# A gated recurrence with attention behind it: q and k projected inside the recurrence, v during attention

## The diff under test

x is loaded by tiles of four steps and turned by TensorE (x_transposes) instead of VectorE. The residual x1 is formed in turned layout (x1T) from hT. Every four steps TensorE forms the sum of squares and projects q and k of these 128 tokens in one fp32 product each, VectorE scales by the token's rms and adds a shift computed once (s_tok), ScalarE squares, VectorE sums per head, GpSimd takes the power -0.5 and norms, TensorE turns. v is projected in the attention's pipeline from x times the gain, its scale (rms_b) is applied by ScalarE, and its rms gets there through a small DMA to DRAM and back. The share of the shift in v is added to the result as cT, and TensorE adds the residual (x1c times the identity) into the output projection. The PSUM banks of the gates are no longer doubled, the scores have four banks instead of two times two, the bias is loaded three times and split in place, and the filler matmuls (keep_open) are gone. In the diff, of which the core is shown, helpers of the layout (slot, tile_of, tile_by_t, heads, flat) only form views.

```diff
+            def rms_to_batches(q):
+                sp.wait_ge(g_rms, q + 1)
+                sp.dma_start(rms_by_tile[q], rms[:, q:q + 1]).then_inc(d_rms, 16)
+                sp.wait_ge(d_rms, 16 * (q + 1))
+                for b in range(BT):
+                    sp.dma_start(rms_b[32 * b + G * q:32 * b + G * q + G, :], rms_by_batch[q, b],
+                                 allow_slow_non_contiguous=True).then_inc(d_rmsb, 16)
...
+            def token_rms(q):
+                pool.wait_ge(v_ms, q + 1)
+                pool.tensor_tensor(rms[:, q:q + 1], ms[:, q:q + 1], half[:, 0:1], ALU.pow).then_inc(g_rms, 1)
+
+            def gained_by_batch(q):
+                pool.wait_ge(v_xg, q + 1)
+                pool.tensor_copy(tile_by_t(xg, q), xg_t[:, :, :, :]).then_inc(g_xg, 1)
+
+            def with_shift(q):
+                pool.wait_ge(v_x1, min(G * q + G + 2, T))
+                pool.wait_ge(v_qk, 1)
+                pool.tensor_tensor(tile_by_t(x1c, q), tile_of(x1T, q), cT[:, :, :].unsqueeze(2).broadcast_to([P, A, G, B]),
+                                   ALU.add).then_inc(g_x1c, 1)
+
+            def head_rms(q):
+                pool.wait_ge(v_ms2, q + 1)
+                pool.wait_ge(g_qkn, q + 1)
+                pool.tensor_tensor(qkr[:, :], qkms[:, :], half[:, :], ALU.pow).then_inc(qk_r, 1)
+
+            def head_norm(q):
+                pool.wait_ge(qk_r, q + 1)
+                pool.wait_ge(p_t, q + 1)
+                pool.tensor_tensor(heads(qkn[:, :]), heads(qk[:, :]), qkr[:, :].unsqueeze(2).broadcast_to([P, 2 * HEADS, DH]),
+                                   ALU.mult).then_inc(g_qkn, 1)
+
+            for q in range(NQ - 1):
+                permuted(2, q + 1)
+                gained_by_batch(q)
+                token_rms(q)
+                with_shift(q)
+                if q >= 1:
+                    head_rms(q - 1)
+                    head_norm(q - 1)
+            gained_by_batch(NQ - 1)
+            token_rms(NQ - 1)
+            with_shift(NQ - 1)
...
+            def x_half(q, dst, t0, done):
+                act.wait_ge(p_xt, q + 1)
+                if G * q + t0 - 2 > 0:
+                    act.wait_ge(v_x1, G * q + t0 - 2)
+                act.activation(dst[:, :, :, :].rearrange("p a s b -> p a (s b)"), psX[:, :, B * t0:B * t0 + 2 * B],
+                               ACT.Copy).then_inc(done, 1)
+
+            def squares(q):
+                act.wait_ge(v_x1, G * q + G)
+                if q >= 1:
+                    act.wait_ge(p_ss, q)
+                act.activation(xsq[:, :, :], tile_of(x1T, q).rearrange("p a t b -> p a (t b)"), ACT.Square).then_inc(a_xsq, 1)
+
+            def qk_squares(q):
+                act.wait_ge(v_qk, q + 2)
+                if q >= 1:
+                    act.wait_ge(v_ss, q)
+                act.activation(sq[:, :], qk[:, :], ACT.Square).then_inc(a_sq, 1)
...
+                if s == 0:
+                    if k == 0:
+                        act.wait_ge(p_stok, 1)
+                        act.activation(s_tok[:, :], psT, ACT.Copy).then_inc(a_k, 4)
+                    if k >= 2:
+                        k_T(k - 2, 0)
+                if s == 1:
+                    x_half(k + 1, xB, 2, a_xb)
+                    if k >= 0:
+                        squares(k)
+                if s == 2:
+                    if k >= 2:
+                        k_T(k - 2, 1)
+                        q_T(k - 2)
+                if s == 3:
+                    if k + 2 < NQ:
+                        x_half(k + 2, xA, 0, a_xa)
+                    if k >= 0:
+                        qk_squares(k)
...
+                act.wait_ge(v_inv, q - NQ + 3)
+                act.activation(qkr[:, :], qkinv[:, :], ACT.Sqrt).then_inc(qk_r, 1)
...
+            def gained(q):
+                dve.wait_ge(v_x1, G * q + G)
+                if q >= 1:
+                    dve.wait_ge(p_qk, q)
+                    dve.wait_ge(g_xg, q)
+                else:
+                    dve.wait_ge(v_gs, 6)
+                dve.tensor_tensor(xg_t[:, :, :, :], tile_of(x1T, q), gainT[:, :, :].unsqueeze(2).broadcast_to([P, A, G, B]),
+                                  ALU.mult).then_inc(v_xg, 1)
...
+                dve.tensor_scalar(ms[:, q:q + 1], psSS, 1.0 / D, EPS, ALU.mult, ALU.add).then_inc(v_ms, 1)
...
+            def scale_and_shift(q):
+                dve.wait_ge(p_qk, q + 1)
                 dve.wait_ge(g_rms, q + 1)
...
+                if q >= 1:
+                    dve.wait_ge(g_qkn, q + 1)
+                dve.scalar_tensor_tensor(out=qk[:, :], in0=psQK, scalar=rms[:, q:q + 1], in1=s_tok[:, :],
+                                         op0=ALU.mult, op1=ALU.add).then_inc(v_qk, 1)
+
+            def head_sums(q):
+                dve.wait_ge(a_sq, q + 1)
+                dve.tensor_reduce(qkss[:, :], heads(sq[:, :]), AX.X, ALU.add).then_inc(v_ss, 1)
+                dve.wait_ge(v_ss, q + 1)
+                if q >= 1:
+                    dve.wait_ge(qk_r, q)
+                dve.tensor_scalar(qkms[:, :], qkss[:, :], 1.0 / DH, EPS, ALU.mult, ALU.add).then_inc(v_ms2, 1)
+
+            def head_inverses(q):
+                dve.wait_ge(v_ms2, q + 1)
+                dve.reciprocal(qkinv[:, :], qkms[:, :]).then_inc(v_inv, 1)
+
+            def head_norm(q):
+                dve.wait_ge(qk_r, q + 1)
+                dve.wait_ge(p_t, q + 1)
+                dve.tensor_tensor(heads(qkn[:, :]), heads(qk[:, :]), qkr[:, :].unsqueeze(2).broadcast_to([P, 2 * HEADS, DH]),
...
             for t in range(T):
-                h_new = H[:, t + 1, :]
-
+                k, s = (t - FIRST) // G, (t - FIRST) % G
+                if t >= 1:
+                    residual(t - 1)
+                if s == 0 and k >= 1:
+                    head_sums(k - 1)
+                if s == 1 and k >= 0:
+                    gained(k)
+                if s == 2 and k >= 0:
+                    mean_square(k)
+                if s == 3 and k >= 0:
+                    scale_and_shift(k)
+                if t == 1:
+                    conditioning()
+                if t == 2:
+                    shifted_v()
+                if t == 3:
+                    shifted_out()
+                    head_gains()
                 dve.wait_ge(p_hn, t + 1)
                 dve.wait_ge(a_r, t + 1)
-                dve.tensor_tensor(rh[:, :], psN[t % 2][:, 0:C], r_sb[:, :], ALU.mult).then_inc(v_rh, 1)
+                dve.tensor_tensor(rh[:, :], psN[:, 0, :], r_sb[:, :], ALU.mult).then_inc(v_rh, 1)
                 dve.wait_ge(v_rh, t + 1)
-                dve.tensor_tensor(npre, psN[t % 2][:, C:2 * C], rh[:, :], ALU.add).then_inc(v_npre, 1)
...
+                dve.transpose(flat(hT[:, (t + 1) % 2, :, :]), h_sb[:, (t + 1) % 2, :]).then_inc(v_hT, 1)
+            residual(T - 1)
+            gained(NQ - 1)
+            head_inverses(NQ - 2)
+            mean_square(NQ - 1)
+            head_norm(NQ - 2)
+            scale_and_shift(NQ - 1)
+            head_sums(NQ - 1)
+            head_inverses(NQ - 1)
+            head_norm(NQ - 1)
...
+            def bias_start(ps, g0, g1):
+                for j in range(J):
+                    pe.matmul(ps[quarter(j)], to_jb[0:BIAS_ROWS, quarter(j)], bias[0:BIAS_ROWS, g0:g1, :], start=True, stop=False,
+                              skip_group_check=True)
...
+            def step(t, phase, more=True, fresh=None):
+
+                h = hT[:, phase % 2, :, :]
+                pe.wait_ge(v_hT, t + 1)
+                gate_part(psR, h, whh, 0, True).then_inc(p_r, 1)
+                gate_part(psN[:, 0, :], h, whh, 2, True).then_inc(p_hn, 1)
+                gate_part(psZ, h, whh, 1, True).then_inc(p_z, 1)
+                if more:
+                    if fresh is not None:
+                        pe.wait_ge((a_xa, a_xb)[(phase + 1) % G // 2], fresh)
+                    pe.wait_ge(a_r, t + 1)
+                    x_part_r(phase + 1)
+                    pe.wait_ge(a_z, t + 1)
+                    x_part_z(phase + 1)
+                    pe.wait_ge(v_npre, t + 1)
+                    x_part_n(phase + 1)
+
+            def sum_squares():
+                for a in range(A):
+                    last = pe.matmul(psSS, xsq[:, a, :], ones_1[:, :], start=a == 0, stop=a == A - 1)
+                last.then_inc(p_ss, 1)
...
+            def project(part):
+                cols = slice(D * part, D * part + D)
+                for a in range(A):
+                    last = pe.matmul(psQK[:, cols], xg_t[:, a, :, :].rearrange("p t b -> p (t b)"), Wqkv[:, a, cols],
+                                     start=a == 0, stop=a == A - 1)
                 return last
...
+            def qk_transposes():
+                for c in range(4):
+                    last = pe.transpose(psT[:, P * c:P * c + P], qkn[:, P * c:P * c + P], ident[:, :])
+                last.then_inc(p_t, 1)
...
+            with pe.Fori(0, TURNS) as turn:
+                t = turn * G + FIRST
+                step(t, 3, fresh=turn + 2)
+
```

(170 more changed lines are left out.)

698 lines of the change are left out of this document (259 added, 439 removed).

## What the kernel has to compute

```python
def cell(h, x):
    gi = x @ W_ih + b_ih
    gh = h @ W_hh + b_hh
    r = sigmoid(i_r + h_r); z = sigmoid(i_z + h_z)
    n = tanh(i_n + r * h_n)
    return (1.0 - z) * n + z * h
...
x = x + GRU(cond, x)
scale, shift = split(cond @ W_emb + b_emb)
xn = rms_norm(x, g_norm) * (1.0 + scale) + shift
q, k, v = split(xn @ W_qkv)
q, k = rms_norm(q, g_q), rms_norm(k, g_k)      # per head
o = softmax(q @ k.T * 16 ** -0.5) @ v
x = x + o + o @ W_out
```

## Baseline

| what | value |
|---|---|
| time before, median of 3 | 166.51 us (165.56 to 169.12) |
| the profiled execution, time / span | 167.15 us / 165.3 us |
| first gate matmul of step 0 starts (it waits for the bias) | 14.32 us |
| the bias's second DMA, in the chain that ended last | 8.28 us from 5.95 us |
| one step in the recurrence, from one hT to the next | 64.55 to 66.97 us |
| last step's new hidden state | 102.78 us |
| first exponential of the attention | 136.41 us |
| one tile of the attention, from maximum to maximum | 146.88 to 149.94 us |
| busy: TensorE / VectorE / ScalarE / GpSimd | 128.5 / 114.9 / 72.0 / 49.8 us |
| mean granted clock of TensorE | 0.959 |

### One profiled run, no edit

How to read it: one execution, slowest core, us unless ns; L and a number is a source line. 1 busy time by engine, 2 the same in 40 slices (tenths; PEclk the granted TensorE clock), 3 DMA queues, 4 the chain that set the end, 5 groups by cost and what they waited for, 6 DMA issues and landing times.

```text
span 165.3 us, 9182 instructions
## 1 busy us (share of the span) xinstructions
PE 128.5 (78%) x3928; PEld 99.9 (60%) x3928; DVE 114.9 (70%) x446; ACT 72.0 (44%) x263; POOL 49.8 (30%) x85
## 2 busy tenths in 40 slices
PE   6945966798877868778687788959998936898762
PEld 2415855596766657666576666748887734665531
DVE  2500476946888888888888888756745538999971
ACT  0300232214334333343333433017999999889520
POOL 6600007937064190221302213500015222343211
PEclk9996599659999999999999999999999999999999
DMA  2997990000200002000020000261000000021121
GB/s 65 237 199 145 195 204 16 6 4 6 63 0 2 0 2 63 0 0 2 2 63 0 0 0 0 65 222 36 2 0 0 4 0 4 0 67 36 35 64 63
DMA packets 13220, 7.75 MB, mean 47 GB/s; under 512 B 9860, under 2 KB 12176, under 8 KB 13200
## 3 DMA queue, kind: packets, MB, share of 16 engines
q1 hardware_dynamic: 12824, 6.69, 17.2%
q10 hardware_dynamic: 376, 0.80, 2.0%
HBM read 5.38 MB, written 2.10 MB: 45 GB/s over the span
## 4 chain that ended last, share of the span: by engine, by line
DVE 48%; ACT 17%; PE 14%; issue 13%; DMA 6%; DVEq 1%; ACTq 0%
ACT vblk L414 6%; DVE u_sb L567 6%; DMA bias<-blow 5%; DVE H L570 5%; PE psS L689 5%; DVE bank L562 4%; PE bank L689 4%; ACT n_sb L391 4%; DVE rh L560 4%; DVE X L504 3%; DVE y L518 3%; DVE sm L629 3%; DVE mx L625 3%; DVE y L515 3%; DVE xT L495 2%
## 5 line engine op out<-in xcount | busy, mean ns | idle before, releaser
L383 ACT ACTIVATE r_sb<-bank 128x64 f32<-128x64 f32 x32 | 7.2, 224 | 50.0 <-PE bank L689 50.0
L689 PE MATMUL bank<-Whh,hT 128*32 128x64 f32 x512 | 14.7, 236 | 14.2 <-DVE hT L573 13.5
L689 PE MATMUL psS<-Wih,xT 128*32 128x64 f32 x1024 | 22.5, 231 | 2.7 <-issue 2.7
L689 PE MATMUL psS<-Whh,hT 128*32 128x64 f32 x1024 | 21.7, 229 | 0.0
L689 PEld LDWEIGHTS bank<-Whh,hT 128*32 128x32 f32 x512 | 9.5, 117 | 18.1 <-DVE hT L573 18.1
L689 PEld LDWEIGHTS psS<-Wih,xT 128*32 128x32 f32 x1024 | 18.6, 118 | 3.1 <-issue 3.1
L326 POOL TENSOR_TENSOR rms<-ms,half 128x4 f32<-128x4 f32 x8 | 8.2, 1027 | 39.6 <-DVE ms L508 39.6
L689 PEld LDWEIGHTS psS<-Whh,hT 128*32 128x32 f32 x1024 | 18.2, 118 | 0.0
L560 DVE TENSOR_TENSOR rh<-psS,r_sb 128x64 f32<-128x64 f32 x32 | 6.7, 210 | 16.5 <-PE psS L689 13.4
L335 POOL TENSOR_TENSOR qkn<-qk,qkr 128x512 f32<-128x512 f32 x8 | 8.4, 1061 | 25.0 <-ACT qkr L407 20.9
L689 PE MATMUL bank<-Wih,xT 128*32 128x64 f32 x512 | 14.7, 236 | 0.6 <-DVE xT L495 0.6
(11 more groups left out here) (112 smaller groups left out, 289.2 us busy)
## 6 DMA issues: line engine op xcount, KB each, us to landing
x_scratch<-X SPq DMA_DIRECT2D x16, 64.0 KB, 1.8
x1tok<-x_scratch SPq DMA_DIRECT2D x1, 1024.0 KB, 5.4
out_dram<-fin SPq DMA_DIRECT2D x8, 128.0 KB, 1.7
Whh<-in_L_cond_W_hh_dram ACTq DMA_DIRECT2D x4, 192.0 KB, 5.6
Wih<-in_L_cond_W_ih_dram SPq DMA_DIRECT2D x4, 192.0 KB, 6.8
Wqkv<-in_L_cond_W_qkv_dram SPq DMA_DIRECT2D x4, 192.0 KB, 4.6
X<-in_x_dram SPq DMA_DIRECT2D x4, 176.0 KB, 5.0
Wemb<-in_L_cond_W_emb_dram SPq DMA_DIRECT2D x4, 128.0 KB
```

The source lines that it names most:

```text
L383: act.activation(r_sb[:, :], psR[t % 2], ACT.Sigmoid).then_inc(a_r, 1)
L689: last = pe.matmul(ps[32 * j:32 * j + 32, :, :], stationary, moving[:, :, C * j:C * j + C], start=start, stop=stop, skip_group_check=True)
```

## Expected

The prediction took VectorE's serial chain, 1.53 us of each 2.42 us step, to bound the recurrence, so longer work there lengthens it. 166.5 + 30 + 14 - 19 - 5 + 6 = 192.5, less overlap 188 us; likely range 174 to 208.

## Measured

New time over old: 1.453, so slower.

The changed kernel takes 242.17 us (median of 4 runs, 239.62 to 244.1) against 166.07 us before (median of 4, one run more than above): the ratio is 1.453, with a 95% interval of 1.445 to 1.462. Ratios compare the fast runs of each kernel; a run over 1.5% above its kernel's fastest is left out of them, but not out of the medians. The profiled execution has a span of 241.0 us (before 165.3 us), and the mean granted clock of TensorE is 0.795 (before 0.959).

The account below looks back on a forecast made before the run.

Parts of the forecast that it names:

- The wait for GpSimd: Recurrence, every fourth step: VectorE waits for GpSimd before scale_and_shift; 7.5 us instead of 2.4, +30 us over six turns.
- TensorE's work between the steps: Recurrence: sum of squares, projections and transposes lengthen two steps of each turn by 1.3 and 0.6 us, +14 us.
- The attention: Attention: TensorE's added matmuls for residual and v make 3.9 us per tile against VectorE's 3.06 us cycle, +6 us.
- The tail: Last hidden state to first exponential: norm and projection stage of 33.6 us becomes a 14.5 us tail, -19 us.
- The start: Loading of the bias: it comes without its second DMA, -5 us.
- The last step of the forecast: Whole kernel: the sum of 192.5 us is lowered a little for overlap, to 188 us.
- The route to the other side: Recurrence: pow hardly over 0.5 us, VectorE doesn't wait, +14 us at most, about 160 us; chance of faster 0.11.

## Looking back

### Why the forecast had the right sign and the wrong size

The main cause of the 76 us is a queue order on GpSimd inside the recurrence. The recurrence has seven turns of four steps, and in six of them VectorE waits 7.5 us (45.0 us in all) to write the scaled q and k, because the buffer is free only after the head norm of the tile before. GpSimd starts on that norm only after an addition that waits for this same step, and then takes a power of 5.45 us before it. With that norm merely moved to the head of GpSimd's turn the kernel took 214.83 us instead of 242.17 us; with the power replaced by a multiplication and the order kept, 212.55 us. The second cause is a ring in the attention: with the v projection issued behind the scores instead of before them the kernel took 227.2 us, and with both orders changed 200.19 us. That gives back 42 of the 76 us; of the other 34 us, 28 lie in the recurrence, and filler matmuls behind it that kept TensorE's clock up gave back 4 (195.75 us).

**The wait for GpSimd: mechanism right, one term too small.** The forecast described this wait, with addition, power and norm in line, and put the step at 7.5 us with 3 us for a 32-wide power, between bounds of 1.0 us and 8 us. The power took 5.45 us and the step 10.03 us. With 5.45 us in its place the term would be 7.5 us in six turns, 45 us instead of 30 us. The forecast's own upper bound of 8 us would have given 60 us here and a sum of 222 us, beyond the 208 us at which its range ended: the range was narrower than the bounds that it was made from. The widths now known lie on a line: 0.59 us for one element per partition, 1.03 us for four, 5.45 us for 32, about 0.16 us for each more.

**TensorE's work between the steps: about right, in part by luck.** +14 us were forecast over seven turns, from 0.42 us for a matmul of 256 columns in two passes; a projection of two such matmuls took 1.13 us at full clock, so that 0.56 us was the price of one. The three other steps of a turn took 3.40, 2.50 and 3.61 us, 2.25 us more than three steps of 2.42 us, or 16 us over seven turns. The 3.40 us are not all added work: after the long wait the granted clock was 0.50 in the 2 us that followed, and the same step takes 2.58 us at a granted clock of 1.00 in a turn without the wait, with the norm at the head of GpSimd's turn.

**The attention: the step that failed.** The forecast counted TensorE's matmuls, found 3.9 us per tile against the cycle of 3.06 us that VectorE sets, and gave +6 us; it was +24.3 us. It compared loads of engines and didn't follow the order of the queues. The values of a tile are projected at the end of TensorE's turn and wait for ScalarE, which is behind that turn's exponentials; the next scores are behind that projection. So scores (1.04 us), maximum and shift (1.4 us), exponentials (0.65 us), v operand (1.95 us) and projection (2.07 us) run one after the other, 7.2 us a tile. The half clock adds to it: a projection took 2.07 us at a granted clock of 0.50 and 1.13 us at full clock in the kernel with both orders mended. Even there a second ring through the same two queues, over ScalarE's copy of the result, v operand, v projection and output projection, holds a tile at 5.54 us, and the attention takes 41 us where it took 29 us before the change.

**The tail: half the gain.** The forecast put the stretch from the last hidden state to the first exponential at 14.5 us instead of 33.6 us, -19 us; it took 24.0 us, and -9.4 us came. Two things were left out of the sum. The token rms goes to DRAM and back: the store of 0.5 KB took 6.92 us until SyncE, which issues these transfers, went on, and four loads 3.9 us more, so that the first v operand started at 181.2 us although the last q and k were ready at 176.5 us; and in the change's own order the first scores stood behind it. And the clock fell to 0.62 in the first 6 us after the last step, which made the projection of the last tile 3.8 us.

**The start: about right.** -5 us were forecast; the first hT (the hidden state turned for TensorE) came at 15.33 us instead of 18.38 us, -3 us. The last step of the forecast, from a sum of 192.5 us to 188 us "for overlap", had no source, and nothing in the runs bears it out.

**The route to the other side.** The forecast held that without the wait for GpSimd the kernel might reach 160 us. With both queue orders mended it took 200.19 us. A turn then still takes 14.9 us (44.74 to 134.39 us for six) where four steps before took 10.2 us (41.34 to 100.27 us for 23 steps): 28 us over six turns. About 15 us in all are gaps of TensorE for which the trace names no cause. Where such a gap falls into the wait for GpSimd, the step lasts 10.03 us with it as without it; with the wait gone the gaps count, and removing a wait of 7.5 us gave back only 5.1 us a turn. Writing the loop out made them 27.5 us and the time 210.09 us; with 72 fewer instructions per turn they stayed. What causes them isn't shown. In the loop it isn't fetching on the instruction queue whose packets grew from 14 to 35 when the loop was written out: with the loop that queue moved nothing between 44.5 and 153 us, where the gaps of six turns lie. What they do coincide with, in each of the seven turns, is the trip of the token rms through DRAM: the gap ends within 0.5 us of the moment at which SyncE sees its small store done, 7.2 to 8.0 us after it was issued. The kernel before has no such store, and only two gaps (2.7 us), both in its first steps. The forecast gave this trip no term, neither in the recurrence nor in the tail. A kernel that sends the rms another way would test it; none was run.

### What to carry to other kernels

An engine's queue is a promise about order: before work is moved into a serial loop, write down for each buffer that is reused which instruction frees it, and which instructions stand ahead of that one in its own queue, with the time of each; a rarely used operation in that line needs a duration of its own at its own width. In a software pipeline follow one ring through all queues rather than compare the engines' loads. A wait that is removed gives back only what no other stall is hidden beneath, so that the gain is to be taken from the trace after the first edit before the second is counted. And where an engine stands for nothing that the trace names, the first look is at what ends at the same moment on the other queues, the transfers among them, turn by turn.

### What the runs showed of the hardware that had not been expected

- GpSimd's power costs by the element: 594, 1027 and 5449 ns for 1, 4 and 32 elements per partition, where a multiplication of 32 took 255 ns.
- A store of 128 pieces of 4 bytes to DRAM held SyncE for 6.92 us in the chain of waits, and 7.2 to 8.0 us inside the recurrence of the kernel with both orders mended, where the output stores of 128 KB land in 1.7 us (median). While that trip was under way, packets of 16 KB on the instruction queue took 2.1 to 3.9 us instead of 0.9 to 1.4 us.
- TensorE stood for up to 4.3 us in a long loop body without a wait that the trace names, once a turn, each time up to about the moment at which a small store to DRAM was done; in straight code, which had been expected to be free of it, there were more such gaps, six of them 1.4 to 1.6 us behind a packet of the instruction queue.
- ScalarE's copy of 32x256 from PSUM took 374 ns without a scale and 464 ns with a scale read per partition.
